# Loads of the later stages' constants and weights: from the first block into steps 1 to 6 of the first stage

### Which function is being tuned?

```python
x = x + L0_attn(layernorm(x))   # causal linear attention with random features, 16 heads of 64  -> stage "favor"
x = x + L0_ffn(layernorm(x))    # gelu MLP + top-8 router                                      -> stage "router"
x = x + L1_attn(layernorm(x))   # cosine attention                                             -> stage "cosine"
x = x + L1_ffn(layernorm(x))    # int4 linear + low rank                                       -> stage "int4"
x = x + L2_attn(layernorm(x))   # selective state space                                        -> stage "mamba"
x = x + L2_ffn(layernorm(x))    # 8 experts, top 2                                             -> stage "experts"
x = x + L3_attn(layernorm(x))   # gated recurrence                                             -> stage "hgrn"
x = x + L3_ffn(layernorm(x))    # 6 layers of local attention + MLP                            -> stage "local"
```

```python
phi(a) = exp(a @ Wfeat - 0.5 * sum(a * a)) / sqrt(128)          # for q and for k
y_t    = sum_{s<=t} (phi(q_t) . phi(k_s)) v_s / (sum_{s<=t} phi(q_t) . phi(k_s) + 1e-6)
out    = y @ Wo
```

### What does the change do?

The constants that the first stage reads (`FAVOR_CONSTS`: ident, ones, heads_of_pair, causal) and its five weights stay in the first block, with both parts of `x`. The block now waits for these four constants only. The other five constants (band, count, inside, blocks, causal_chunks) are issued by SP in step 1 of the first stage, behind `send_norm(0)`; the router's weights are issued in step 2 behind `send_norm(1)`, cosine's in step 3, int4's in step 4, mamba's in step 5 and hgrn's in step 6, each behind that step's `send_inverse` and `send_norm`. At the end of the stage SP waits for all nine constants. The branch for a program whose first stage is not favor is not taken in this program.

```diff
--- before.py
+++ after.py
@@ -140,6 +140,7 @@
     HALF = INNER // 2
     N = GROUPS * PAIRS
     OUTS = 11
+    LOADS = 1
     A_BANK, F_BANK, S_BANK, O_BANK, DEN_BANK, X_BANK = 0, 1, 3, 5, 6, 7
     FIRST, LAST = -PAIRS, N + 7
     group_of, pair_of = (lambda n: n // PAIRS), (lambda n: n % PAIRS)
@@ -209,6 +210,12 @@
                         send_inverse(n)
                     if (n := within(i - 1)) is not None:
                         send_norm(n)
+                    if i == LOADS:
+                        for tile, source in w["later_consts"]:
+                            sp.dma_start(tile, source).then_inc(w["consts_loaded"][0], 16)
+                    if 0 < i - LOADS <= len(w["later"]):
+                        w["later"][i - LOADS - 1].load(sp)
+                sp.wait_ge(*w["consts_loaded"])
 
             @block.tensor
             def _(pe):
@@ -2690,6 +2697,7 @@
                 sp.wait_ge(stored, 16 * GROUPS)
 
 
+FAVOR_CONSTS = ("ident", "ones", "heads_of_pair", "causal")
 STAGES = ["favor", "router", "cosine", "int4", "mamba", "experts", "hgrn", "local"]
 
 
@@ -2822,17 +2830,27 @@
             def _(sp):
                 rows = t["L0_attn_x"].rearrange("b (t p) d -> p (b t) d", p=P)
                 sp.dma_start(x[:, 0:GT, :], rows[:, 0:GT, :]).then_inc(x_first, 16)
-                for n in consts:
+                for n in FAVOR_CONSTS:
                     sp.dma_start(consts[n], t[n]).then_inc(consts_loaded, 16)
                 ws["favor"].load(sp)
                 sp.dma_start(x[:, GT:TILES, :], rows[:, GT:TILES, :]).then_inc(x_rest, 16)
-                for name in ("router", "cosine", "int4", "mamba", "hgrn"):
-                    ws[name].load(sp)
-                sp.wait_ge(consts_loaded, 16 * len(consts))
-                if stages[0] != "favor":
+                sp.wait_ge(consts_loaded, 16 * len(FAVOR_CONSTS))
+        later_consts = [n for n in consts if n not in FAVOR_CONSTS]
+        ws["favor"].tiles["x_loaded"] = (x_first, x_rest)
+        ws["favor"].tiles["later"] = [ws[name] for name in ("router", "cosine", "int4", "mamba", "hgrn")]
+        ws["favor"].tiles["later_consts"] = [(consts[n], t[n]) for n in later_consts]
+        ws["favor"].tiles["consts_loaded"] = (consts_loaded, 16 * len(consts))
+        if stages[0] != "favor":
+            with nc.Block() as block:
+                @block.sync
+                def _(sp):
+                    for n in later_consts:
+                        sp.dma_start(consts[n], t[n]).then_inc(consts_loaded, 16)
+                    for name in ("router", "cosine", "int4", "mamba", "hgrn"):
+                        ws[name].load(sp)
+                    sp.wait_ge(consts_loaded, 16 * len(consts))
                     sp.wait_ge(x_first, 16)
                     sp.wait_ge(x_rest, 16)
-        ws["favor"].tiles["x_loaded"] = (x_first, x_rest)
         for stage in stages:
             if "experts" not in ws and stage not in FIRST_STAGES:
                 early.close()
```

### Where does the old version spend its time?

How to read it: one execution, slowest core, us unless ns; L and a number is a source line. 1 busy time by engine, 2 the same in 40 slices (tenths; PEclk the granted TensorE clock), 3 DMA queues, 4 the chain that set the end, 5 groups by cost and what they waited for, 6 DMA issues and landing times.

```text
span 6533.1 us, 129746 instructions
## 1 busy us (share of the span) xinstructions
PE 5913.1 (91%) x51745; PEld 3255.2 (50%) x51745; DVE 4335.4 (66%) x7178; ACT 3443.6 (53%) x5560; POOL 2269.2 (35%) x1589
## 2 busy tenths in 40 slices
PE   7999888999777678998689999999999999999998
PEld 3555554445432224765445555555555555555554
DVE  4656433444278884333778888888878888888885
ACT  3444325666344443434556666666665666666664
POOL 0111101222034442000055555555555555555553
PEclk9999978999778888998899999999999999999998
DMA  5555301222100000000011111111111111111111
GB/s 138 115 116 118 88 0 39 51 50 52 43 5 0 0 0 1 1 0 1 24 33 31 39 43 36 34 47 36 32 43 40 34 40 40 34 37 45 38 36 26
DMA packets 278322, 259.09 MB, mean 40 GB/s; under 512 B 36469, under 2 KB 268950, under 8 KB 277526
## 3 DMA queue, kind: packets, MB, share of 16 engines
q1 hardware_dynamic: 277750, 251.14, 16.6%
HBM read 30.82 MB, written 2.10 MB: 5 GB/s over the span
## 4 chain that ended last, share of the span: by engine, by line
PE 38%; DVE 4%; issue 3%; POOL 3%; ACT 2%; DMA 0%; POOLq 0%; SPq 0%; DVEq 0%; ACTq 0%
PE banks L2222 8%; PE banks L2257 6%; PE banks L2292 5%; PE banks L2277 5%; PE banks L2235 4%; PE banks L2309 3%; PE banks L2331 2%; PE banks L2281 2%; DVE local_probs L2527 2%; PE banks L2242 2%; POOL local_rot L2621 1%; ACT local_probs L2423 1%; POOL local_ssum L2613 1%; DVE local_gate L2552 1%; PE banks L2305 1%
## 5 line engine op out<-in xcount | busy, mean ns | idle before, releaser
L2613 POOL TENSOR_TENSOR local_ssum<-local_sq 128x512 f32<-128x512 f32 x384 | 695.0, 1810 | 2140.9 <-ACT local_sq L2401 2140.7
L2621 POOL TENSOR_TENSOR local_rot<-local_rot,local_inv_all 128x512 f32<-128x512 f32 x768 | 958.8, 1281 | 90.5 <-DMA local_inv_all<-local_inv 90.1
L2222 PE MATMUL banks<-local_y,local_Wqkv 128*128 128x512 f32 x1536 | 821.1, 616 | 64.3 <-ACT local_sq L2401 61.5
L2423 ACT ACTIVATE local_probs<-local_probs,local_npeak 128x1152 f32<-128x1152 f32 x384 | 482.7, 1257 | 353.8 <-DVE local_probs L2527 353.8
L2527 DVE TENSOR_TENSOR local_probs<-banks,band 128x576 f32<-128x576 f32 x768 | 546.2, 753 | 183.4 <-PE banks L2257 178.1
L2507 DVE TENSOR_TENSOR local_rot<-banks,local_rotary_scaled 128x512 f32<-128x512 f32 x768 | 525.8, 685 | 190.0 <-PE banks L2222 184.1
L2401 ACT ACTIVATE local_sq<-banks 128x512 f32<-128x512 f32 x768 | 459.6, 598 | 242.7 <-DVE local_sin L2508 236.0
L2417 ACT COPY local_v<-banks 128x512 f32<-128x512 f32 x384 | 225.3, 587 | 594.7 <-PE banks L2235 594.2
L2514 DVE TENSOR_TENSOR local_rot<-local_rot,local_sin 128x1024 f32<-128x1024 f32 x384 | 502.5, 1308 | 41.1 <-DVE local_sin L2508 1.4
L2257 PEld LDWEIGHTS banks<-local_rot 32*128 32x128 f32 x12288 | 415.4, 185 | 225.1 <-issue 206.2
L2508 DVE TENSOR_TENSOR local_sin<-banks,local_rotary_scaled 128x512 f32<-128x512 f32 x768 | 522.6, 681 | 0.0
(11 more groups left out here) (401 smaller groups left out, 10636.1 us busy)
## 6 DMA issues: line engine op xcount, KB each, us to landing
local_inv_all<-local_inv SPq DMA_DIRECT2D x768, 128.0 KB, 2.7
favor_half_norm_all<-favor_half_norm SPq DMA_DIRECT2D x512, 128.0 KB, 3.0
cosine_inv_all<-cosine_inv SPq DMA_DIRECT2D x256, 128.0 KB, 2.6
favor_rden<-favor_inv SPq DMA_DIRECT2D x256, 64.0 KB, 2.1
local_Wqkv<-in_L_ffn_Wqkv_quads SPq DMA_DIRECT2D x36, 256.0 KB, 2.9
local_Wo<-in_L_ffn_Wo_quads SPq DMA_DIRECT2D x6, 512.0 KB, 4.1
experts_w_W<-in_L_ffn_W SPq DMA_DIRECT2D x1, 2048.0 KB
out<-x SPq DMA_DIRECT2D x8, 256.0 KB, 2.3
```

The lines of the kernel that those rows point to most:

```text
L2222: pe.matmul(seqs(banks[:, QK_BANK, :]), Wqkv[:, at:at + P], y_group(g), start=True, stop=True).then_inc(qk_projected, 1)
L2423: act.activation(a, a, ACT.Exp, bias=npeak[:, layer:layer + 1], scale=SCALE).then_inc(exped, 1)
L2613: pool.tensor_tensor(ssum[:, n % 2, m, :], sq[:, 0, :], sq[:, 1, :], ALU.add).then_inc(square_summed, 1)
L2621: pool.tensor_tensor(a, a, twice(inv_all[:, n % 2, m, of_seq(s)]), ALU.mult).then_inc(united, 1)
```

### How fast was the old version?

| | |
|---|---|
| median of 3 runs | 6543.52 us (6542.13 to 6544.08) |
| the profiled execution's own time | 6534.91 us |
| its span, first to last instruction | 6533.1 us |
| PE busy | 5913.1 us, 91% of the span |
| DVE busy | 4335.4 us, 66% |
| ACT busy | 3443.6 us, 53% |
| POOL busy | 2269.2 us, 35% |
| stretch before the first stage | 0 to 37.4 us, no work on PE, DVE or ACT |

### What was expected?

SP's issuing alone was taken to set the end of the first block, with DVE's first work at 37.50 us. Head start 23.7 less 2.8 for moved loads gives 20.9 us off 6543.5: 6522.6, said as 6523; range 6514 to 6534.

### What happened to the run time?

The edit hardly moved the run time (-0.31%).

Seven runs of each kernel: 6544.08 us before, 6522.72 us after (6515.92 to 6528.21). The ratio is 0.9969, with a 95% interval of 0.9957 to 0.9980, so 13 to 28 us faster.

What follows compares the result with a forecast made beforehand.

Steps and rivals of the forecast that it cites:

- The first block and the late `x`: DVE starts at 8.8 us, not 37.50; `x` lands at 19.45; copy of q at 20.8: head start 23.7 us.
- rival 1: First block: rest of `x` lands by about 14.4 us, so the whole shift counts, 25.9 us: 6517.6; chance 0.10.
- The loads of steps 2 and 3: First stage: router's and cosine's loads make norm(2) and norm(3) late, costing 0.9 and 1.0 us.
- The sign of waits of 2 us or less: Expected trace: `lower` waits for the norm's transfers, not PE, in steps 4 and 5, by 2 us or less.
- The loads of step 5: First stage: mamba's loads make inverse(1) 2.5 us late against 2.7 us of cover; cost 0.
- the cover of 2.7 us: Slack for a late inverse(1): 1.55 us between landing and use, plus 1.17 us before PE's `values`.
- The loads of step 6: First stage: hgrn's loads make inverse(2) 3.6 us late against 2.7 us of cover; cost 0.9 us.
- Rival 3: First stage: PE's clock rises one fill step later, adding 3.7 us: 6526.3; chance 0.15.
- Rival 2: Every moved issue delays the step behind it by its own length, 21.9 us in all: 6541.7; chance 0.10.
- Rival 4: Norms queue behind the weights' data; the six steps pay 42 us, kernel 18.4 us slower: 6562; chance 0.05.
- The sum: Whole kernel: head start of 23.7 us less 2.8 us for the moved loads, 20.9 us off.
- The signs: Trace rows named beforehand as support or refutation; an untouched later stage changing its length would show the forecast wrong.

Runs made afterwards that it cites:

- two columns each: The changed kernel with the 43 moved issues in place but each moving only two columns, whole tensors following from step 10; one run, 6520.56 us.
- x in three parts: The changed kernel with the second group of `x` given a transfer and semaphore of its own; 0.9970 of the kernel before, 6517.47 us.

### Why the prediction came true, and which step of it was wrong

- *The first block and the late `x`* held: DVE's start was put at 8.8 us and came at 9.04, the landing of `x` at 19.45 and came at 18.97, the copy of q at 20.8 and came at 20.23. The head start is 24.3 us for 23.7. That `x` waits last (against rival 1) is the 6.95 us in DVE's row. Of the 28.5 us by which DVE's start moved, waiting for `x` cost 4.2, where 5.0 was forecast; giving the second group a transfer of its own took 3.4 of them back.
- *The loads of steps 2 and 3*, put at 0.9 + 1.0, cost 1.7 + 0.2 in the intervals 4-5 and 5-6. The sum held by errors that cancelled. norm(2) came later than computed, as its eight sends took 6.02 us, not 5.24 (the row at 48.78): `lower` started 3.4 us late in step 4 (57.38 against 77.99 - 24.27 + 0.22 = 53.94), where I had 2.05. But the slack behind it took 1.7 us, where I had counted 1.13; in step 5 `lower` was 2.0 late (68.11 against 88.48 - 24.27 + 1.93 = 66.14) and only 0.2 was lost. The sign of waits of 2 us or less missed in both steps: 4.06 and 2.58.
- *The loads of step 5* are the step that failed. They were put at 0 and cost 4.5 us, measured as the interval 6-7 and removed by taking mamba's loads out. Two terms were too small. First, SP's backlog: I had inverse(1) 2.5 us late. ACT had made it at 74.71 + 0.42 = 75.13, and it was issued at 80.56, 5.4 late. Of the 2.9 us more, two slow sends are 1.6 (6.0 us in place of 5.2, at 48.78 and 68.80), the constants 0.5 (2.9 in place of 2.4) and mamba's issues 0.4 (5.7 in place of 5.3); the rest is in smaller pieces. Against the cover of 2.7 us this leaves 2.7, and PE's wait is 2.81. Second, PE's clock: from the start of `values` to the next copy of q it was 90.19 - 85.42 = 4.77 us, where before, from 94.16 to the copy of step 6 at 97.34, the same work took 3.18: 1.6 us more, at a granted clock that fell to the lower level right behind the wait. 2.8 + 1.6 is the 4.4 or 4.5 measured.
- *The loads of step 6*, put at 0.9, cost 0.1, and nothing either once mamba's were gone. With two columns each they cost 1.7, as step 5 had then lost only 1.3: the long halt in step 5 of the changed kernel gave SP time to catch up. This last reading fits the rows and was not tried by itself.
- *Rival 3, the clock,* was looked for at the wrong place. In the changed kernel the later rise cost 0.2 us (the interval 1-2). But the clock did take time in step 6, and in one execution of the kernel with loads one per step the rise came a step later and took 3.2 us, near the 3.7 of rival 3. The Trainium skill (TensorE: Matmul & The Clock Gate, Part 1: The HAM clock gate) says that an idle stretch brings the throttled clock back. The trace agrees in so far as the clock fell behind PE's wait of 2.81 us; behind the waits of 2.1 us in the last stage it fell at some and not at others.
- *Rival 2* (no cover) fell: 21.9 us of issues cost 4.5 us where their bytes were taken away. *Rival 4* fell with it: with the bytes it is 6.7.
- *The sum*, then, is 24.3 - 6.7 = 17.6 us where 23.7 - 2.8 = 20.9 was forecast: the cost of the moved loads was mis-sized by 3.9 us. That the median of the seven runs, 6522.72 us, lies next to the forecast 6523 is luck, not proof of the sum: its interval of 13 to 28 us holds 17.6 and 20.9 alike, and the untouched later stages differ by up to 10 us between executions.
- *The signs.* One named for being wrong did show: an untouched stage changed its length, from 3267.0 to 3273.7 us. The changed kernel took 3270.5 there in its second execution and x in three parts 3266.8, so it is the execution and not the change.

What stays open: why the clock falls behind one wait and not behind another like it. In the first stage it fell in all three executions with a wait of 2.0 us or more in step 6 (the changed kernel twice, x in three parts), and behind none of 1.66 us or less in steps 6 and 7 of the others; in the last stage it fell behind two of five waits of 2.1 us in the kernel before, at one of them with no transfer during the wait.

### What carries over to other kernels?

When loads are moved out of a prologue, price their issues as a backlog that runs from step to step on the issuing engine, with the sends measured under load, and look for the first step whose cover is smaller than that backlog; one load per step, into the idle time that the engine has anyway, cost nothing here where the same loads in bunches cost 6.7 us. After a prologue is cut, read what the first work waits for next: here it was a transfer of which the first step needed one seventh. And an idle stretch of the tensor engine can cost more than its length: 4.4 us for a wait of 2.8 here.

### What did the runs show of the hardware that was not expected?

PE's clock fell from 1.00 to 0.50 behind a wait of about 2 to 2.8 us in the middle of a dense stage, which made a wait of 2.8 us cost 4.4. Behind equal waits of 2.1 us in the last stage it fell at two of five places in one execution and at all five in another, and the length of that untouched stage, 3267 to 3274 us, goes with the number of these falls. The rise at the start of the work came at times that differed by a whole step between two executions of the same kernel: the same pair of matmuls took 2.08 us at 35.36 in one and 1.12 at 33.81 in the other, with the same work ahead of it, and this made 3.2 us of the lead.
